# Two graph layers on one core: gathers, masks and keys redistributed between GpSimd and VectorE, second-layer values in quarters

### What is the reference?

```python
def layer0(x, W, b, src, dst):
    neigh_sum = segment_sum(x[src], dst, num_segments=N)
    deg = segment_sum(ones, dst, num_segments=N)
    mean = neigh_sum / maximum(deg, 1.0)[:, None]
    neigh_agg = where(deg[:, None] > 0, mean, x)
    return relu(concatenate([x, neigh_agg], -1) @ W.T + b)

def layer1(x, src, dst, edge_type, node_type, W_Q, W_K, W_V, W_edge, mu):
    Q, K, V = (type_matmul(x, W, node_type) for W in (W_Q, W_K, W_V))
    k_t = type_matmul(K[src], W_edge, edge_type)
    scores = sum(Q[dst] * k_t, -1) / sqrt(d) * mu[edge_type]
    attn = sparse_softmax(scores, dst, N)
    return segment_sum(V[src] * attn[:, None], dst, num_segments=N)

x = layernorm(x + layer0(x, ...))
x = layernorm(x + layer1(x, ...))
```

### Which lines change?

- First layer: GpSimd no longer scales the edge weights nor builds the edge keys; VectorE does (`weights` in step 0, `edge_keys` in quarters in steps 1 and 2). The nine whole-row digit operations become 27 on a third of the columns each, later in the step.
- `belong` becomes seven column comparisons of bf16 `iota_g` in place of one broadcast comparison. VectorE's order in a step changes: the layer norm of the late tile and the node sums come earlier, masks later. The places of the picks in TensorE's order are listed by hand, some ScalarE copies move.
- Second layer: the value products go in four quarters, each waiting for its own quarter of the transposed exponentials; two quarters run at the end of a block's step and two within the next. The key transposes go in halves, the second half at the head of the next step, ahead of mask and scores; the PSUM banks are shared out anew.

```diff
-        iota_g = sb("iota_g", [P, P])
+        iota_g = sb("iota_g", [P, P], BF16)
...
-        KEY_BANK = (4, 5, 6, 4)
-        PROB_BANK = (5, 6, 4, 5)
+        KEY_BANK = (4, 5, 4, 5)
+        PROB_BANK = (6, 4, 5, 6)
         DIGIT_OPS = 9
+        DIGIT_COLS = [k * CBLKS // 3 * P for k in range(4)]
+        DIGIT_ALL = 3 * DIGIT_OPS
         DIGIT_STEP = 4
+        KEY_OPS = 4
+        KEY_COLS = [k * NAT // KEY_OPS for k in range(KEY_OPS + 1)]
...
-            PICK_AT = [-(-c * TILES // GCOLS) for c in range(GCOLS)]
+            PICK_AT = [3, 4, 7, 10, 14, 17, 18, 19, 22, 24, 25, 28, 29, 31, 33, 37, 42, 44]
...
-            def score(k):
-                for g in range(4):
+            def score(k, groups):
+                for g in groups:
                     if g == 0:
                         pe.wait_ge(queries_ready, k.b + 2)
                     elif g == 1 and k.b + 2 <= NBLK:
                         wait_window(k.b + 2)
-                    if k.b == 0 and g > 0:
-                        pe.wait_ge(keysT_ready, g + 1)
+                    elif g >= 2:
+                        pe.wait_ge(keysT_ready, k.b * 4 + g + 1)
                     mm = pe.matmul(bank[g], queries[:, :], keysT[:, g, :], start=False, stop=True, skip_group_check=True)
-                mm.then_inc(score_ps, 1)
-
-            def transpose_keys(k):
-
-
-                for g in range(4):
+                if g == 3:
+                    mm.then_inc(score_ps, 1)
+
+            def transpose_keys(k, half):
+
+
+                for g in range(2 * half, 2 * half + 2):
                     if g % 2 == 0:
-                        rows_of = min(RUN, NCOLS - k.b * COLS - g // 2 * RUN)
-                        pe.wait_ge(l1_rows[2 * k.u + g // 2], (k.fill * RUN + rows_of) * 16)
-                    if g == 3:
-                        pe.wait_ge(keysT_ready, k.b * 4 + 1)
+                        rows_of = min(RUN, NCOLS - k.b * COLS - half * RUN)
+                        if half == 1 and k.b > 0:
+                            pe.wait_ge(prob_copied, k.b * 4 - 1)
+                        pe.wait_ge(l1_rows[2 * k.u + half], (k.fill * RUN + rows_of) * 16)
                     for j in range(4):
                         tr = pe.transpose(bank[KEY_BANK[g]][:, j * P:(j + 1) * P], kv_ring[k.u][:, g * 4 + j, 0:D],
                                           identf[:, :])
...
-                    if g == 0 and not ahead:
+                    if g == 0:
                         pe.wait_ge(prob_ready, k.b + 1)
                     elif g < 3 and ahead:
-                        pe.wait_ge(keysT_ready, (k.b + 1) * 4 + (g + 2))
+                        pe.wait_ge(keysT_ready, (k.b + 1) * 4 + g)
                     elif g == 3:
                         pe.wait_ge(prob_copied, k.b * 4 + 1)
                     for j in range(4):
...
                         tr = pe.transpose(bank[PROB_BANK[g]][:, j * P:(j + 1) * P], probT[:, at:at + P], identf[:, :])
                     tr.then_inc(probT_ps, 1)
 
-            def wait_prob(k):
-                pe.wait_ge(prob_copied, k.b * 4 + 4)
-
-            def values(k):
-                for j in range(COLS):
+            def values(k, g):
+                pe.wait_ge(prob_copied, k.b * 4 + g + 1)
+                for j in range(g * 4, g * 4 + 4):
                     mm = pe.matmul(bank[7][:, 0:D], prob[:, j, :], kv_ring[k.u][:, j, D:2 * D],
-                                   start=(j == 0), stop=(j == COLS - 1))
-                mm.then_inc(values_ps, 1)
+                                   start=(j == 0), stop=(j == COLS - 1), skip_group_check=True)
+                if g == 3:
+                    mm.then_inc(values_ps, 1)
 
             def wait_window(w):
                 pe.wait_ge(typed_loaded[w % 2], 16 * (w // 2 + 1))
 
-            def project_window(w):
+            def project_window(w, alone):
+
+
                 at = (2 + w % 2) * WIN
                 for t in range(NT):
-                    mm = pe.matmul(bank[7][:, at:at + WIN], wq_s[:, t, :], typed_rows[w % 2][:, t, :], start=(t == 0),
-                                   stop=(t == NT - 1))
+                    mm = pe.matmul(bank[7][:, at:at + WIN], wq_s[:, t, :], typed_rows[w % 2][:, t, :],
+                                   start=(alone and t == 0), stop=(t == NT - 1), skip_group_check=True)
                 mm.then_inc(queries_ps, 1)
 
...
-                project_window(w)
-            for n in range(-1, NBLK + 1):
+                project_window(w, True)
+            transpose_keys(blk(0), 0)
+            for n in range(NBLK + 1):
                 old, new, older = blk(n), blk(n + 1), blk(n - 1)
                 if old:
                     if n == 0:
-                        pe.wait_ge(keysT_ready, 1)
-                    score(old)
+                        pe.wait_ge(keysT_ready, 2)
+                    transpose_keys(old, 1)
+                    mask(old)
+                    score(old, (0, 1))
                 if older:
-                    wait_prob(older)
+                    values(older, 2)
+                if old:
+                    score(old, (2, 3))
                 if old and n + 2 <= NBLK:
-                    project_window(n + 2)
+                    project_window(n + 2, not older)
                 if older:
-                    values(older)
+                    values(older, 3)
                 if new:
-                    transpose_keys(new)
+                    transpose_keys(new, 0)
                 if old:
                     transpose_prob(old, 1 if new else 0)
-                if new:
-                    mask(new)
+                    values(old, 0)
+                    values(old, 1)
...
-            def copy_keys(k):
-                for g in range(4):
+            def copy_keys(k, half):
+                for g in range(2 * half, 2 * half + 2):
                     act.wait_ge(keysT_ps, k.b * 4 + g + 1)
                     act.activation(keysT[:, g, :], bank[KEY_BANK[g]], ACT.Copy).then_inc(keysT_ready, 1)
 
...
+            for n in range(NBLK + 1):
                 old, new, older = blk(n), blk(n + 1), blk(n - 1)
                 if old:
+                    copy_keys(old, 1)
                     exponent(old)
                 if new:
-                    copy_keys(new)
+                    copy_keys(new, 0)
...
-                dve.tensor_tensor(belongs[h], col_keys[:, 1, first:first + HALF].unsqueeze(2).broadcast_to([P, HALF, P]),
-                                  iota_g[:, :].unsqueeze(1).broadcast_to([P, HALF, P]), ALU.is_equal).then_inc(belongs_ready, 1)
+                for j in range(HALF):
+                    ins = dve.tensor_scalar(belongs[h][:, j, :], iota_g[:, :], col_keys[:, 1, first + j:first + j + 1], None,
+                                            ALU.is_equal)
+                ins.then_inc(belongs_ready, 1)
...
+            def weights():
+                dve.wait_ge(L["small"], 16)
+                dve.wait_ge(L["weights"], 80)
+                for e in range(ET):
+                    dve.tensor_scalar(we_s[:, e, :], we_s[:, e, :], mu_b[:, e:e + 1], SCALE, ALU.mult, ALU.mult
+                                      ).then_inc(weights_ready, 1)
+
+            def edge_keys(k):
+                at = slice(KEY_COLS[k], KEY_COLS[k + 1])
                 if k == 0:
+                    dve.wait_ge(L["etype"], 48)
+                dve.scalar_tensor_tensor(key_f[:, at], src_n[:, at], float(ET), et_n[:, at], ALU.mult, ALU.add
+                                         ).then_inc(keys_nat, 1)
+
...
             def l0(i, late, early):
-                if DIGIT_STEP <= i < DIGIT_STEP + DIGIT_OPS:
-                    digit_op(i - DIGIT_STEP)
                 if i > 0:
                     join_parts(i - 1, (i - 1) % 2)
+                if late:
+                    normalise_x1(late)
                 if i + 1 < ND:
                     hot(i + 1, (i + 1) % 2, 2)
-                    belong(i + 1, 0)
                 if i > 0:
                     add_nodes(i - 1)
                 if late:
                     by_types(late)
+                if i + 1 < ND:
+                    hot(i + 1, (i + 1) % 2, 3)
                 if early:
                     mean(early, added(i))
                 if i + 1 < ND:
-                    for q in range(3, BATCHES):
+                    for q in range(4, BATCHES):
                         hot(i + 1, (i + 1) % 2, q)
+                    belong(i + 1, 0)
+                if i == 0:
+                    weights()
+                if 1 <= i <= KEY_OPS // 2:
+                    for k in range(2 * i - 2, 2 * i):
+                        edge_keys(k)
+                if DIGIT_STEP <= i < DIGIT_STEP + DIGIT_ALL:
+                    digit_op(i - DIGIT_STEP)
                 if late:
                     copy_low(late)
                 add_runs(i)
...
                     relu(early)
                 if i + 2 < ND:
                     hot(i + 2, i % 2, 1)
-                if early:
```

(67 more changed lines are left out.)

### What does the profiler show before the change?

One profiled execution on the slowest core, in us unless ns is written; L12 is line 12 of the kernel. 1 busy time (PEld: TensorE's weight loads), 2 busy tenths in 40 slices (PEclk: granted clock), 3 DMA queues, 4 the chain that ended last, 5 costly groups with the idle time before them and its releaser, 6 DMA issues.

```text
span 3593.6 us, 38408 instructions
## 1 busy us (share of the span) xinstructions
PE 2624.0 (73%) x13802; PEld 1872.9 (52%) x13802; DVE 1555.8 (43%) x4730; ACT 1152.3 (32%) x2057; POOL 2243.6 (62%) x2302
## 2 busy tenths in 40 slices
PE   3687888888877827776677777777777777777776
PEld 1355656555655625555555555555555555555555
DVE  8476777666766613223223332333222333322223
ACT  4344544444544412222222222222222222222222
POOL 7655666555656454666666666666666666666664
PEclk9799999999999968777787877787788887777778
DMA  6244454444444342333333333333333333333332
GB/s 157 66 118 110 130 142 130 118 114 123 130 120 128 111 126 71 99 100 100 100 100 103 101 100 97 101 100 100 100 101 103 102 100 101 100 99 100 101 100 69
DMA packets 256960, 384.03 MB, mean 107 GB/s; under 512 B 100640, under 2 KB 189003, under 8 KB 250625
## 3 DMA queue, kind: packets, MB, share of 16 engines
q0 software_dynamic: 108112, 273.13, 27.8%
q1 hardware_dynamic: 146833, 107.53, 9.9%
q10 hardware_dynamic: 1824, 0.92, 0.1%
HBM read 304.30 MB, written 77.13 MB: 106 GB/s over the span
## 4 chain that ended last, share of the span: by engine, by line
POOL 41%; PE 22%; issue 17%; another core or an unknown queue 13%; DVE 5%; ACT 2%; DMA 0%; ACTq 0%; DVEq 0%; POOLq 0%
POOL ring L722 40%; PE banks L777 9%; PE banks L769 4%; PE banks L803 3%; PE banks L850 1%; ACT picks L1138 1%; PE banks L862 1%; PE banks L855 1%; PE banks L865 1%; POOL ring L717 1%; PE banks L792 1%; PE banks L992 0%; DVE more_belongs L1414 0%; DVE sums L1383 0%
## 5 line engine op out<-in xcount | busy, mean ns | idle before, releaser
L722 POOL DMA_INDIRECT ring<-kv_table,src_n x1563 | 1486.4, 951 | 793.9 <-issue 447.6
L1005 PE MATMUL banks<-identf,ring 128*128 128x128 f32 x1568 | 433.7, 372 | 628.0 <-issue 470.0
L717 POOL DMA_INDIRECT ring<-x_part_rows,work x462 | 474.7, 1027 | 307.8 <-PE banks L803 149.4
L1005 PEld LDWEIGHTS banks<-identf,ring 128*128 128x128 f32 x1568 | 248.3, 181 | 786.5 <-issue 543.2
L777 PE MATMUL banks<-sums,picks 128*126 128x385 bf16 x2401 | 610.6, 344 | 34.5 <-ACT picks L1138 16.9
L1138 ACT ACTIVATE picks<-banks 128x343 bf16<-128x343 f32 x882 | 434.2, 512 | 550.0 <-PE banks L769 300.4
L1227 ACT ACTIVATE work<-banks 128x512 f32<-128x512 f32 x392 | 213.4, 598 | 876.0 <-remote 599.4
L1623 DVE SCALAR_TENSOR_TENSOR sums<-sums,corr,banks 128x128 f32<-128x128 f32 x98 | 34.1, 347 | 1020.5 <-remote 1013.9
L1219 ACT ACTIVATE work<-banks,negmax 128x2048 f32<-128x2048 f32 x98 | 192.8, 1968 | 813.3 <-issue 713.1
L777 PEld LDWEIGHTS banks<-sums,picks 128*126 128x126 bf16 x2401 | 332.9, 143 | 150.4 <-issue 54.3
L769 PE MATMUL banks<-sums 128*128 128x343 bf16 x882 | 287.6, 327 | 166.8 <-issue 92.8
(11 more groups left out here) (260 smaller groups left out, 2370.9 us busy)
## 6 DMA issues: line engine op xcount, KB each, us to landing
kv_table<-ring SPq DMA_DIRECT2D x48, 1024.0 KB
ring<-kv_table,src_n POOLq DMA_INDIRECT x1563
sums<-x_typed SPq DMA_DIRECT2D x99, 128.0 KB
x_typed<-work SPq DMA_DIRECT2D x49, 256.0 KB
ring<-x_part_rows,work POOLq DMA_INDIRECT x462
x_part_rows<-sums SPq DMA_DIRECT2D x7, 675.5 KB, 8.2
src_n<-x_part_rows,work POOLq DMA_INDIRECT x224
sums<-x_rows SPq DMA_DIRECT2D x51, 64.0 KB
```

The source lines that it names most:

```text
L717: pool.indirect_dma_start(near[k % RUNS][:, j, :], None, part_dram, bass.IndirectOffsetOnAxis(ap=col_ids[:, first + j:first + j + 1], axis ...
L722: pool.indirect_dma_start(kv_ring[u][:, j, :], None, table, bass.IndirectOffsetOnAxis(ap=of, axis=0)).then_inc(l1_rows[2 * u + j // RUN], 16)
L1005: tr = pe.transpose(bank[KEY_BANK[g]][:, j * P:(j + 1) * P], kv_ring[k.u][:, g * 4 + j, 0:D], identf[:, :])
```

### How long did it take before?

| | before |
|---|---|
| median of three runs | 3592.1 us |
| profiled execution | 3595.41 us |
| span of the profile | 3593.6 us |
| mean granted TensorE clock | 0.836 |
| TensorE (matmul) busy | 2624.0 us, 73% |
| GpSimd busy | 2243.6 us, 62% |
| VectorE busy | 1555.8 us, 43% |
| ScalarE busy | 1152.3 us, 32% |
| chain that ended last, share of GpSimd | 41% |
| chain that ended last, share of TensorE | 22% |

### Faster or slower?

Slower: a run takes 5.4% more time than it did.

| | before | after |
|---|---|---|
| median of 10 runs, us | 3584.66 (3570.69 to 3605.16) | 3786.12 (3755.50 to 3794.23) |
| ratio, 95% interval | | 1.0536 (1.0500 to 1.0571) |
| profiled execution, us (span) | 3595.41 (3593.6) | 3818.39 (3816.6) |
| mean granted TensorE clock | 0.836 | 0.833 |
| first gather of the second layer, us from the start | 1281.1 | 1288.4 |

The change made the kernel 5.4% slower by the ratio of comparable runs (the two medians lie 5.6% apart). The profiled execution of after is 32 us above its median, so its rows hold a little more than the medians' difference of 201 us. The maxima tell where the time went: between the first and the last of them lie 2212.8 us before and 2427.7 us after, so 215 of the 223 us between the two profiles are the second layer's, 2.2 us in each of 98 blocks.

A forecast was written before the change was run, and what follows sets the result against it. The prediction took GpSimd's gathers, with landing and TensorE's wait for rows, to bound the second layer. Savings of 285 us there and 40 us in the first layer gave 3592 − 325 = 3267 us, range 3190 to 3400.

The forecast's parts named there:

- What bounds the second layer before: Second layer: a ring of gathers (20.1 us), landing (about 2 us) and TensorE's row wait, about 23.1 us a block.
- The older values end early in the step, so the stall vanishes (−285 us): Second layer: values ending some 10 us into the step remove about 2.9 of 3.3 us stall, 98 blocks, 285 us.
- TensorE's chain is about 18 us, so GpSimd's 20.1 us stays the longer: Second layer: scores, maximum, exponential, transposes and half the values take about 18 us, below GpSimd's 20.1 us a block.
- The strongest way to the other side: Second-layer value quarters break TensorE's stream, its chain sets 23.6 us a block; first layer loses; about 3640 us; slower 0.04.
- The first layer gains 40 us: First layer: cheaper bf16 row masks and set-up jobs moved off GpSimd save 0.8 us a step, 40 us.

### Why was the prediction wrong?

The cause: beside GpSimd's gathers, TensorE's value products, and what stands behind them in its fixed order, complete long after the end that the profile records. Before the change the values stood behind the scores. The change put three quarters of them (24 recorded matmuls, 8 of them between the scores' halves) ahead of the scores' end. So the scores, which before were complete at their recorded end in every block, are complete 5.1 us late on average, and 3 to 11 us late in half the blocks; in the others the key transposes that the scores need are late, by 4.1 to 12.5 us. The maximum, the exponential, the values and the release of the ring slot follow the scores, and a block takes 25.3 us instead of 23.1: 2.2 × 98 = 216 us, against 201 us between the medians. What shows it: with the gathers left out after the third block, the same order ran in 16.3 us a block with no completion late. With only the values put back behind the scores, no score was late in any of 60 blocks and the block took 23.3 us, although half of the key transposes stayed ahead of them.

- *What bounds the second layer before* was read as a ring of gathers (20.1 us), landing and a 3.3 us wait of GpSimd for the values, and those for the second half of the rows. The 20.1 and the 3.3 us were right, their meaning was not. In one block the values were recorded as over at 2014.93 and taken up by VectorE at 2023.56. The prediction saw that gap and laid it to TensorE standing at the wait for rows behind them. But the values were really not done. In the kernel before, their semaphore came 8.8 us behind the recorded end on average, late in every block. With gathers that ran without a pause and no wait of TensorE for rows, completions were later still (88 us for the values); with gathers in three blocks only, TensorE stood at other waits, and none was late. GpSimd's stall is the pause in which TensorE finishes what it could not while the gathers ran: in all 87 blocks between 1500 and 3500 us the values came through 2.9 to 3.3 us after the last gather's end.
- *The older values end early in the step, so the stall vanishes (−285 us).* This is the first step that failed. In 25 of 55 blocks the values were recorded 13 to 15 us after the first gather, no earlier than before, and completed 2.8 to 3.0 us after the last one. In 28 they were recorded only 23 to 29 us after the first gather, when GpSimd had stood for 3 us and more. GpSimd's stall grew from 3.3 to 5.4 us a block.
- *TensorE's chain is about 18 us, so GpSimd's 20.1 us stays the longer.* This is the step that decided the sign. As a chain without gathers it was sized well: 16.3 us at a granted clock of 0.92, by an estimate at most 18.9 us at 0.78. Beside gathers it is another chain, for the durations it was summed from are recorded ends, and those are not completions. With gathers running without a pause the same work took 213 to 235 us a block.
- *The strongest way to the other side* named the value quarters and TensorE's chain at 23.6 us a block. The place was right, and the size short: 25.3 us. Its ground, that the waits break TensorE's stream, was not: without gathers the same order ran in 16.3 us. It got a chance of 0.04 for all that is slower.
- *The first layer gains 40 us.* It gained nothing. The row masks became dearer, 7 × 0.27 = 1.9 us instead of 1.09; TensorE was busy 241 of 300 us instead of 248, so it got no more done in that stretch. With this part of the change alone the kernel took 3611.53 us against 3570.65, ratio 1.0123 (1.0039 to 1.0207).

That TensorE's recorded end may be wrong is known: the Trainium skill, "Perfetto Trace Analysis", section "Tensor Engine Instruction (MATMUL, LD_WEIGHTS)", says that it is computed from the instruction's size, and that the semaphore is pushed when PSUM has acknowledged the write. This case's traces agree, and show how far the recorded end and the semaphore can lie apart: 0.01 us in every block without gathers, up to 11 us for scores beside them.

What the two engines share isn't shown. Out, by the runs, are the ring's memory (reading another tile changed no block), the bytes (rows of 64 bytes: 5036 us; of 1024: 5043 us) and transfers as such (plain loads with 141 GB/s: 16.3 us a block). The Trainium skill, "DMA: Bandwidth & Descriptors", section "SWDGE vs HWDGE vs iDMA", says that GpSimd's transfers have their descriptors computed by GpSimd and put into rings in SBUF, and that those which the hardware generates for SyncE do not go that way. The runs agree with a cost on the first way alone (213 us a block against 16.3); whether it is the rings they don't tell. Open too is why lateness begins where it does. With gathers that never pause every TensorE instruction takes one gather, but in normal running the 16 small probability transposes in the first 5 us of the 16 gathers, and the 512-column scores that end 8.5 to 10.0 us after the first gather, were on time in the kernel before. Whether it is the number of gathers issued so far, the number of TensorE's instructions, or something in the value products themselves that separates them from the values isn't shown. The values alone it isn't: with them put back behind the scores, the 8 query products that stand between scores and values were late as well, by 1.1 to 7.1 us in 41 of the 52 blocks that have their update, where before it was 5 of 44.

### What carries over to other kernels?

TensorE's recorded ends are modelled: before summing a chain from them, compare the recorded end of a signalling matmul with the start of an instruction that was idle and waited for it alone; a "remote" release there is a warning. Where GpSimd gathers by indirect transfers beside TensorE, put the products that start the next chain first, and those that can be late without harm behind them: 24 small matmuls behind the scores instead of ahead of them were worth 2.0 us of 25.3. A stall of the gathering engine may be the time in which another engine catches up. By this account, which no run here tried, taking it away wins nothing unless fewer TensorE instructions are to be done beside the gathers.

### What did the runs show of the hardware?

- Indirect gathers by GpSimd without a pause let TensorE do one instruction per gather: 1.40 us for each weight load or matmul, 168 of them a block, 213 to 235 us for a block that takes 16.3 alone. The size of the rows (64 or 1024 bytes) made no difference, and the gather itself slowed only from 0.96 to 1.09 us.
- In normal running, with 16 gathers a block, completions of TensorE came up to 11 us behind the records for the scores and up to 12.5 us for key transposes. The values of the kernel before, late in every block, were complete 2.9 to 3.3 us after the last gather's end in all 87 blocks looked at. What was recorded early in the 16 gathers there (probability transposes in the first 5 us, scores until 8.5 to 10.0 us in 57 of 61 blocks) was on time.
- The granted clock followed: 0.50 while TensorE was starved (the lower level, 1.2 GHz), 0.92 in the same kernel once the gathers were over, and 0.78 to 0.79 where both run.
- A bf16 comparison of 128 × 128 by a column took 0.27 us on VectorE, so seven cost 1.9 us, more than the one of 128 × 896 with a broadcast operand (1.09 us).
